# Key row, pair rows, table clearing, low parts, norm and counts rearranged in a graph-network kernel on one core

## The chip, the cores and the metric

The program runs on one core of a Trainium2 chip. The metric is the time of one execution on the device, in microseconds (us). A core has TensorE (PE, the matrix engine), VectorE (DVE), ScalarE (ACT), GpSimd (POOL) and SyncE (SP, which here only starts DMA transfers). Each runs its own list of instructions in order, and semaphores tie the lists together.

## What is computed

Two graph layers over 384 nodes of 1024 features, each followed by a residual and a layernorm. There are 6528 edges, with a kind for the first layer and one of 8 relations for the second.

```python
# layer 0: masked attention of 16 heads
q = x @ wq.T + bq
k = x @ wk.T + bk
v = x @ wv.T + bv
q2, k2, v2 = heads(q @ wiq.T + biq), heads(k @ wik.T + bik), heads(v @ wiv.T + biv)
mask = jnp.full((N, N), -jnp.inf)
mask = mask.at[src, dst].set(softplus(type_w)[edge_type - 1])   # the last edge wins; the diagonal gets w[3] where empty
attn = softmax(einsum('hnd,hmd->hnm', q2, k2) * scale + mask[None])
x = layernorm(x + out @ wo.T + bo)                               # out = attn @ v2
# layer 1: relations and a gate
u = x @ root + bias
for r in range(8):
    sums = segment_sum(x[src] * (edge_type == r)[:, None], dst, n)
    cnt = segment_sum(edge_type == r, dst, n)
    u = u + (sums / jnp.maximum(cnt, 1.0)[:, None]) @ weight[r]
z = concatenate([u, x], axis=1) @ w_gate + b_gate
x = layernorm(x + jnp.tanh(u) * z + x * (1.0 - z))
```

## The kernel before

**Units.** All weights are cut into 144 units of 128 x 1024 (512 KB). Units 0 to 23 are q, k, v; 24 to 39 the second projections of q and k; 40 to 47 that of v; 48 to 55 WO; 56 to 63 root; 64 to 127 the relations; 128 to 143 the gate. SP loads each into a ring of four places (`raw`). Every product is made of three matmuls of high and low parts: ACT copies `raw` to `w_hi`, and `raw - w_hi` becomes `w_lo` on DVE (`next_lo`) for the early units or on POOL (`split_lo`) for most of the later ones. PE waits on `lo_split` for a unit and gives `unit_done` back, which frees the place for a later unit's `w_hi`. From WO on a unit is three row tiles (`n_tile`, node tiles t = 0, 1, 2).

**The tables.** The edges are held as 51 columns of 128. DVE makes rows of integers from them (pair = source and target, place = pair and relation, kind). POOL stores the pair row and the place row to memory and broadcasts both to all partitions (`key_a`, `key_b`, `key_c`), PE turns the rows into columns (`cols`), and in every unit from 4 on DVE compares one column group with the broadcast row (`find_group`, line 857) to learn which edge is the last or first of its pair or place, and how many there are. From that come the targets `place_at` of 51 indirect DMAs that POOL issues one after the other for counts (`send_count`, line 498), and of 26 and 25 for the mask (`send_mask`, line 474; `send_late`, line 486). Each waits for the landing of the one before of its kind. The tables lie in memory, are cleared beforehand (counts by SP behind the raw loads 4 to 11, the mask tables by POOL), and are loaded when done: the mask before the softmax, the counts as `a_hi` (4.7 MB) before root.

**Attention.** For each of 24 groups of score tiles DVE adds the mask and makes the row minimum (`logits`, line 928, with `sm`), ACT takes the exponential, DVE inverts the sum, POOL scales (`prob`, line 519), PE transposes (line 1170) and multiplies with v. In the same loop PE does WO units 48 to 51, whose low parts are made by POOL after the sixth probability group. In front of the first group POOL sends ten counts alone (`ALONE`), and one behind most of the groups.

**Norm and root.** WO's last two units run tile by tile, so that each tile's norm can begin: statistics on DVE (`norm_stats`), `inv_std` on POOL (lines 538, 541), `apply_norm` on ACT (line 692), transposes on PE (`turn_x1`, line 1271). PE then sums the counts of each relation with ones (`count`, three matmuls, line 1283), ACT takes them off (`take_counts`, line 705), and DVE checks that all stay under 4096 (`counted`, line 1022) and makes all reciprocals at once (line 1037). All eight counts lie between the first root tiles. Each engine reads `counted` as a register to choose between two forms of the relations loop. ACT makes the high parts of root's units 60, 61 and 62 one behind the other, each as soon as its place in the ring is free (`unit_done`), and then waits for `counted`.

## Time and profile before

| | |
|---|---|
| median of 3 runs | 815.06 us (811.89 to 816.29) |
| the profiled execution | 812.02 us |
| its span in the trace | 810.2 us |
| mean granted clock of TensorE | 0.968 of full speed |
| PE busy | 760.2 us, 94% |
| POOL busy | 429.2 us, 53% |
| DVE busy | 366.1 us, 45% |
| ACT busy | 290.8 us, 36% |
| moved by DMA | 100.94 MB, mean 125 GB/s |

All times of the trace count from the start of the span. The rest of an execution, 1.8 us, lies around it. An engine's idle time is ended by a releaser, the last event that its next instruction waited for. Columns like `x40` are numbers of instructions.

### The profile page before, as it was taken

What the parts mean: (1) busy time and instruction counts of PE and PEld (TensorE: products, weight loads), DVE (VectorE), ACT (ScalarE), POOL (GpSimd) and SP (SyncE); (2) the same over time, 40 slices, a digit from 0 to 9 for tenths busy, and PEclk for the clock granted to TensorE, in tenths of its full rate; (3) what the DMA queues carried; (4) which work ended last, traced back from release to release, by engine and by line L of the source; (5) the groups of instructions that cost most, each with busy time, mean ns of one, the idle gap of its engine ahead of it and who ended that gap; (6) DMA issues with size and microseconds to landing.
All of it is one profiled execution on the core that took longest, in us unless ns stands there. A gap on an engine that the chain in (4) does not pass through costs nothing.

```text
span 810.2 us, 10669 instructions
## 1 busy us (share of the span) xinstructions
PE 760.2 (94%) x3743; PEld 657.6 (81%) x3743; DVE 366.1 (45%) x770; ACT 290.8 (36%) x452; POOL 429.2 (53%) x283
## 2 busy tenths in 40 slices
PE   7988999998787799979999999999999999999995
PEld 6988999996565578768788888888888888888874
DVE  5749997444336483279422222222222222222975
ACT  4424333333354584363233333322322333323422
POOL 4217888875368772625444444444444444435841
PEclk9998999999799799998999999999999999999998
DMA  8895455445310017604333333332222233334302
GB/s 309 322 420 159 139 133 141 127 131 136 98 7 1 1 14 295 258 33 157 109 103 102 104 104 104 104 104 104 103 93 94 99 104 104 104 105 131 124 32 78
DMA packets 34678, 100.94 MB, mean 125 GB/s; under 512 B 12121, under 2 KB 12123, under 8 KB 33878
## 3 DMA queue, kind: packets, MB, share of 16 engines
q1 hardware_dynamic: 24048, 91.24, 32.6%
q0 software_dynamic: 10256, 9.16, 5.7%
q8 instruction: 19, 0.31, 0.2%
q10 hardware_dynamic: 342, 0.13, 0.1%
q14 instruction: 13, 0.11, 0.0%
HBM read 92.93 MB, written 7.58 MB: 124 GB/s over the span
## 4 chain that ended last, share of the span: by engine, by line
PE 60%; DMA 16%; POOL 14%; issue 5%; DVE 3%; ACT 1%; SPq 0%; ACTq 0%; POOLq 0%; DVEq 0%
PE bank L1095 16%; PE bank L1097 16%; PE bank L1096 16%; DMA count_table<-found,place_at 8%; POOL count_table L498 5%; PE bank L1326 4%; PE bank L1323 4%; DMA key_b<-key_rows 3%; POOL mask_table L474 3%; POOL late_table L486 3%; DMA raw<-weights 3%; POOL w_lo L439 1%; PE bank L1170 1%; PE bank L1156 1%; DMA key_rows<-erow_f 1%
## 5 line engine op out<-in xcount | busy, mean ns | idle before, releaser
L439 POOL TENSOR_TENSOR w_lo<-raw,w_hi 128x1024 fp32r<-128x1024 f32 x97 | 240.0, 2497 | 234.7 <-ACT w_hi L595 183.1
L595 ACT ACTIVATE w_hi<-raw 128x1024 fp32r<-128x1024 f32 x104 | 110.0, 1058 | 218.3 <-PE bank L1097 198.9
L1097 PE MATMUL bank<-w_hi,mean_lo 128*128 128x512 f32 x384 | 150.7, 392 | 0.0
L1096 PE MATMUL bank<-w_lo,mean_hi 128*128 128x512 f32 x384 | 150.5, 392 | 0.0
L1095 PE MATMUL bank<-w_hi,mean_hi 128*128 128x512 f32 x384 | 149.5, 389 | 0.8 <-DVE mean_lo L1049 0.8
L1046 DVE TENSOR_TENSOR bank<-bank,rcount 128x384 f32<-128x384 f32 x64 | 36.2, 566 | 221.4 <-PE bank L1326 221.4
L498 POOL DMA_INDIRECT count_table<-found,place_at x51 | 86.8, 1701 | 48.6 <-DMA count_table<-found,place_at 31.6
L1097 PEld LDWEIGHTS bank<-w_hi,mean_lo 128*128 128x128 f32 x384 | 72.0, 188 | 15.2
L1095 PEld LDWEIGHTS bank<-w_hi,mean_hi 128*128 128x128 f32 x384 | 72.2, 188 | 14.8 <-DVE mean_lo L1049 1.2
L1096 PEld LDWEIGHTS bank<-w_lo,mean_hi 128*128 128x128 f32 x384 | 72.0, 188 | 13.8
L1095 PE MATMUL bank<-xt_hi,w_hi 128*128 128x384 f32 x192 | 66.4, 346 | 8.8 <-DVE w_lo L792 4.8
L1097 PE MATMUL bank<-xt_hi,w_lo 128*128 128x384 f32 x192 | 66.1, 344 | 0.0
L1096 PE MATMUL bank<-xt_lo,w_hi 128*128 128x384 f32 x192 | 66.0, 344 | 0.0
L1323 PE MATMUL bank<-a_hi,x1h_hi 128*128 (+1 forms) x192 | 64.8, 337 | 1.0 <-issue 1.0
L1326 PE MATMUL bank<-a_hi,x1h_lo 128*128 (+1 forms) x192 | 65.6, 342 | 0.0
L563 ACT ACTIVATE w_hi<-raw 128x1024 fp32r<-128x1024 f32 x40 | 42.2, 1059 | 64.9 <-PE bank L1097 59.6
L792 DVE TENSOR_TENSOR w_lo<-raw,w_hi 128x1024 fp32r<-128x1024 f32 x44 | 53.7, 1219 | 15.5 <-ACT w_hi L563 9.8
L1049 DVE TENSOR_TENSOR mean_lo<-bank,mean_hi 128x384 fp32r<-128x384 f32 x64 | 35.7, 558 | 40.2 <-ACT mean_hi L741 40.2
L1095 PEld LDWEIGHTS bank<-xt_hi,w_hi 128*128 128x128 f32 x192 | 37.6, 196 | 9.8 <-issue 9.8
L741 ACT ACTIVATE mean_hi<-bank 128x384 fp32r<-128x384 f32 x64 | 31.5, 492 | 38.8 <-DVE bank L1046 38.8
L474 POOL DMA_INDIRECT mask_table<-mask_value,place_at x26 | 30.7, 1179 | 25.5 <-DMA mask_table<-absent 17.2
L1096 PE MATMUL bank<-t_lo,w_hi 128*128 128x384 f32 x128 | 42.8, 334 | 0.0
(178 smaller groups left out, 1389.0 us busy)
## 6 DMA issues: line engine op xcount, KB each, us to landing
raw<-weights SPq DMA_DIRECT2D x144, 512.0 KB, 3.3
count_table<-nothing SPq DMA_DIRECT2D x8, 576.0 KB, 7.3
a_hi<-count_table SPq DMA_DIRECT2D x1, 4608.0 KB, 14.6
key_a<-key_rows POOLq DMA_DIRECT2D x2, 1536.0 KB, 16.7
key_b<-key_rows POOLq DMA_DIRECT2D x1, 1728.0 KB, 27.6
xt_raw<-x_t SPq DMA_DIRECT2D x4, 384.0 KB, 7.6
key_b<-key_rows POOLq DMA_DIRECT2D x1, 1536.0 KB, 14.8
x<-x_nat SPq DMA_DIRECT2D x1, 1536.0 KB, 6.5
```

Source lines behind the costliest of these rows:

```text
L439: g.tensor_tensor(w_lo[:, s], raw[:, s], w_hi[:, s], ALU.subtract).then_inc(lo_split, 1)
L474: g.indirect_dma_start(mask_table, bass.IndirectOffsetOnAxis(ap=place_at[:, c:c + 1], axis=0), mask_value[:, c:c + 1], None).then_inc(mask ...
L498: g.indirect_dma_start(count_table, bass.IndirectOffsetOnAxis(ap=place_at[:, EC + c:EC + c + 1], axis=0), found[:, EC + c:EC + c + 1], Non ...
L563: a.activation(w_hi[:, s], raw[:, s], ACT.Copy).then_inc(hi_split, 1)
L595: a.activation(w_hi[:, s], raw[:, s], ACT.Copy).then_inc(hi_split, 1)
L792: d.tensor_tensor(w_lo[:, s], raw[:, s], w_hi[:, s], ALU.subtract).then_inc(lo_split, 1)
L1046: d.tensor_tensor(bank[6 + b][:, 0:N], bank[6 + b][:, 0:N], rcount[:, bass.ds(r * N, N)], ALU.mult).then_inc(mean_scaled, 1)
L1095: mm(dst, l_hi, r_hi, start=start, stop=False)
L1096: mm(dst, l_hi, r_lo, start=False, stop=False)
L1097: return mm(dst, l_lo, r_hi, start=False, stop=stop)
L1323: mm(dst, x1h_hi[:, s], a_hi[:, m], start=s_ == 0, stop=False)
L1326: last = mm(dst, x1h_lo[:, s], a_hi[:, m], start=False, stop=s_ == NT - 1)
```

## The change

- The ten operations on the edge rows stand first on DVE. A key = pair x 16 + relation takes the place of the place row in the comparisons. POOL stores this one row as soon as it is made and broadcasts it once, in two pieces; ACT makes the pair rows from it (scale 1/16, to integers), in ten pieces inside units 2 to 10. Finds begin at unit 3.
- SP clears the mask tables and the counts (three, three and two behind raw units 5, 6 and 7). The diagonal's default comes by a DMA of 128 x 3 single elements.
- Lone counts: four. The low parts of WO units 48 to 51 are made by DVE in the probability loop. SP loads units 52 to 59 before `a_hi`.
- After the probabilities POOL does a count before each split of WO's last four units, two more counts, and then the splits of root alternating with `inv_std`; unit 58's low part is DVE's.
- WO's last three units run tile by tile, with the first transposes of x1 inside; root's first four units run tile by tile. The eight counts stand between the tiles of root's units 60 to 62, and ACT takes them off between its high parts.
- The maximum is made in two parts, and the reciprocals one relation at a time.

```diff
-FIND_FROM = 4
-ALONE = 10
+FIND_FROM = 3
+ALONE = 4
...
+WO_LAST = 3
...
+            load(RING, 0)
+            sp.dma_start(late_image, absent[:, :]).then_inc(late_cleared, 16)
+            sp.dma_start(mask_image, absent[:, :]).then_inc(mask_cleared, 16)
             for r in range(R):
-                load(RING + r, r % RING)
+                if r % 3 == 0:
+                    load(RING + 1 + r // 3, 1 + r // 3)
                 sp.dma_start(count_image[:, r * PAIRS:(r + 1) * PAIRS], nothing[:, :]).then_inc(count_cleared, 16)
-            with sp.Fori(1 + R // RING, U_WO // RING + 1) as i:
...
+            with sp.Fori(U_WO // RING + 1, U_ROOT // RING + 1) as i:
+                for j in range(RING):
+                    load(i * RING + j, j)
             sp.wait_ge(count_sent, 16 * EC)
             sp.dma_start(a_hi[:, :].bitcast(F32), count_image).then_inc(a_loaded, 16)
...
+            pool.wait_ge(rows_made, 1)
+            pool.dma_start(key_row[0, :].rearrange("(c p) -> c p", p=P), erow_f[:, 3 * P:4 * P]).then_inc(rows_stored, 16)
+            pool.wait_ge(rows_stored, 16)
+            at = 0
+            for row in keys:
+                pool.dma_start(row[:, :], key_row[0, at:at + row.shape[1]].partition_broadcast(P)).then_inc(keys_loaded, 16)
+                at += row.shape[1]
             pool.wait_ge(lo_split, FIRST_LO)
...
             for j in range(FIRST_LO, RING):
                 split_lo(j, j)
...
+            pool.wait_ge(mask_cleared, 16)
+            pool.wait_ge(diag_made, 1)
+            pool.dma_start(mask_diag, diag[:, :], allow_slow_non_contiguous=True).then_inc(diag_placed, 16)
...
-                if (g_ < EARLY or g_ % 2) and counted_to < EC:
+                if g_ < EARLY or g_ % 2:
                     send_count(counted_to)
                     counted_to += 1
-                if g_ == EARLY - 1:
-                    pool.wait_ge(lo_split, U_WO)
-                    for j in range(RING):
-                        split_lo(U_WO + j, j)
...
+            pool.wait_ge(lo_split, U_WO + RING)
+            for j in range(RING):
+                send_count(counted_to + j)
+                split_lo(U_WO + RING + j, j)
+            for c in range(counted_to + RING, EC):
+                send_count(c)
...
-            for t in range(NT):
-                inv_std(t)
-            for j in range(RING // 2, RING):
-                split_lo(U_ROOT + j, j)
+            split_lo(U_ROOT, 0)
+            inv_std(0)
+            split_lo(U_ROOT + 1, 1)
+            inv_std(1)
+            pool.wait_ge(lo_split, U_ROOT + 3)
+            split_lo(U_ROOT + 3, 3)
+            inv_std(2)
...
-            act.wait_ge(small_loaded, 48)
-            with act.Fori(0, 2) as i:
+            def take_pairs(n):
+
+                c0, c1 = (EARLY_GROUPS, LATE_GROUPS)[n % 2][n // 2]
+                for a0, a1 in ((c0, min(c1, 2 * KEY)), (max(c0, 2 * KEY), c1)):
+                    if a0 < a1:
+                        ins = split_pairs(a0, a1)
+                ins.then_inc(pairs_made, 1)
...
+            act.wait_ge(small_loaded, 32)
+            for j in range(KT):
+                take_tile(j, j)
+                split_next(0, j)
...
+                if j == FIND_FROM - 1:
+                    act.wait_ge(keys_loaded, 32)
+                    take_pairs(0)
+                if j >= FIND_FROM - 1:
+                    take_pairs(j - FIND_FROM + 2)
...
+                    if j < 2 * len(EARLY_GROUPS) - KT + FIND_FROM - 2:
+                        take_pairs(KT - FIND_FROM + 2 + j)
...
             apply_norm(0, slice(0, D), x1, x1_made)
+            split_unit(U_ROOT + 1)
             take_x1t(0)
-            for r in range(R // 2):
-                take_counts(r)
+            split_unit(U_ROOT + 2)
             apply_norm(1, slice(D, 2 * D), x1, x1_made)
+            split_unit(U_ROOT + 3)
             take_x1t(1)
...
             for u in range(U_ROOT + RING, U_REL - 1):
                 split_unit(u)
+                for r in range(3 * (u - U_ROOT - RING), min(3 * (u - U_ROOT - RING) + 3, R)):
+                    take_counts(r)
...
+            v.wait_ge(edges_loaded, 16)
...
+            after(d.tensor_scalar(erow_h[:, :], src_row, 7, None, ALU.logical_shift_right))
+            after(d.scalar_tensor_tensor(erow_a[:, :], src_row, float(PAIRS), dst_row, ALU.mult, ALU.add))
+            after(d.scalar_tensor_tensor(pair_f, erow_h[:, :], float(N - P * PAIRS), erow_a[:, :], ALU.mult, ALU.add))
+            d.scalar_tensor_tensor(key_f, pair_f, float(RELS), rel_row, ALU.mult, ALU.add).then_inc(rows_made, 1)
...
+                finds += [(C_PAIR, pair_row, C_PAIR, EARLY_GROUPS[n], mask_placed),
+                          (C_PAIR, pair_row, C_PAIR, LATE_GROUPS[n], late_placed),
+                          (C_PLACE, key_row_of, C_KEY, COUNT_GROUPS[n], count_placed)]
...
                 if 0 <= i < len(finds):
-                    key, row, group, placed = finds[i]
-                    find_group(key, row, group, sum(c1 - c0 for _, _, (c0, c1), _ in finds[:i]), placed)
+                    k, row, key, group, placed = finds[i]
+                    if row is pair_row:
+                        v.wait_ge(pairs_made, i // 3 * 2 + i % 3 + 1)
+                    find_group(k, row, key, group, sum(c1 - c0 for _, _, _, (c0, c1), _ in finds[:i]), placed)
...
+            for j in range(RING - 1):
+                next_lo(U_WO + j)
             take_v_lo(2)
+            next_lo(U_WO + RING - 1)
...
+            v.wait_ge(cnt_taken, R - 2)
+            after(d.tensor_reduce(most[:, 0:1], rcount[:, 0:(R - 2) * N], AX.X, ALU.max))
+            v.wait_ge(cnt_taken, R)
+            after(d.tensor_reduce(most[:, 1:2], rcount[:, (R - 2) * N:R * N], AX.X, ALU.max))
+            after(d.tensor_tensor(most[:, 0:1], most[:, 0:1], most[:, 1:2], ALU.max))
+            d.tensor_scalar(counted[:, :], most[:, 0:1], EXACT, None, ALU.is_lt).then_inc(counted_made, 1)
...
-            after(d.tensor_scalar(rcount[:, :], rcount[:, :], 1.0, None, ALU.max))
-            d.reciprocal(rcount[:, :], rcount[:, :]).then_inc(rc_made, 1)
...
+            def invert_count(r):
+
+                one = rcount[:, r * N:(r + 1) * N]
+                d.tensor_scalar(one, one, 1.0, None, ALU.max).then_inc(rc_made, 1)
+                v.wait_ge(rc_made, r * 2 + 1)
+                d.reciprocal(one, one).then_inc(rc_made, 1)
...
+            invert_count(0)
+            for r in range(R):
+                take_means(r)
+                if r + 1 < R:
+                    invert_count(r + 1)
...
+            pe.wait_ge(rows_made, 3)
+            pe.wait_ge(const_made, 6)
+            for n in range(4):
+                nc.tensor.transpose(bank[7][:, n * EC:(n + 1) * EC], erow_f[:, n * P:(n + 1) * P],
+                                    ident[0:EC, 0:EC]).then_inc(cols_turned, 1)
...
-            for k in range(4, KT - 2):
+            for k in range(4, KT - WO_LAST):
...
+            for t in range(NT):
+                for k in range(KT - WO_LAST, KT):
+                    if t == 0:
+                        pe.wait_ge(lo_split, U_WO + k + 1)
+                    last = n_tile(k % RING * UNIT, o_hi, o_lo, k * N, t, False, k == KT - 1)
+                    if t == NT - 1:
+                        last.then_inc(unit_done, 1)
+                        if k == KT - WO_LAST:
+                            turn_x1(0)
+                    elif k == KT - 1:
+                        last.then_inc(wo_summed, 1)
...
             for t in range(NT):
...
-                for k in range(2):
+                pe.wait_ge(x1t_ready, 2 * t + 2)
+                for k in range(RING):
                     if t == 0:
                         pe.wait_ge(lo_split, U_ROOT + k + 1)
...
+                    elif k == 0:
+                        turn_x1(t + 1)
+            pe.wait_ge(ones_made, 1)
+            counted_of = 0
+            for k in range(RING, KT - 1):
+                pe.wait_ge(lo_split, U_ROOT + k + 1)
+                for t in range(NT):
+                    last = n_tile(k % RING * UNIT, x1t_hi, x1t_lo, k * N, t, False, False)
+                    if t == NT - 1:
+                        last.then_inc(unit_done, 1)
+                    if counted_of == 0:
+                        pe.wait_ge(a_loaded, 16)
+                    for _ in range(2 if k == KT - 2 and t == 0 else 1):
+                        if counted_of < R:
+                            count(counted_of, False)
+                            counted_of += 1
```

On POOL, from the first clearing to the first mask placement, before:

```order
L443 DMA late_table<-absent 128x1152 [waits const_made,lo_split]
L439 TENSOR_TENSOR w_lo<-raw,w_hi 128x1024 [waits hi_split] x2
L449 DMA key_rows<-erow_f 51x128 [waits rows_made]
L449 DMA key_rows<-erow_f 51x128
L455 DMA key_a<-key_rows 128x3072 [waits rows_stored]
L455 DMA key_b<-key_rows 128x3072
L455 DMA key_c<-key_rows 128x384
L459 DMA mask_table<-absent 128x1152 [waits absent_made]
L455 DMA key_a<-key_rows 128x3072
L455 DMA key_b<-key_rows 128x3456
L474 DMA mask_table<-mask_value,place_at 147584x1 [waits mask_cleared,mask_placed,value_made]
```

and after:

```order
L468 DMA key_row<-erow_f 51x128 [waits rows_made]
L472 DMA keys_a<-key_row 128x3072 [waits rows_stored]
L472 DMA keys_b<-key_row 128x3456
L465 TENSOR_TENSOR w_lo<-raw,w_hi 128x1024 [waits hi_split,lo_split]
L465 TENSOR_TENSOR w_lo<-raw,w_hi 128x1024 [waits hi_split]
L479 DMA mask_table<-diag 128x3x1 [waits diag_made,mask_cleared]
L494 DMA mask_table<-mask_value,place_at 147584x1 [waits diag_placed,mask_placed,value_made]
```

The key row goes ahead of POOL's two low parts, three broadcasts are gone, and both clears have left POOL.

On POOL, from the end of the probabilities to the norm (L498 and L518 are counts, L439 and L465 low parts, L538 to L556 the norm), before:

```order
L519 TENSOR_SCALAR prob_67<-prob_67,sm 128x384
L498 DMA count_table<-found,place_at 1179776x1 [waits count_sent]
L529 UNCONDITIONAL_BRANCH
L439 TENSOR_TENSOR w_lo<-raw,w_hi 128x1024 [waits hi_split] x4
L529 REGISTER_ALU
L529 COMPARE_AND_BRANCH
L439 TENSOR_TENSOR w_lo<-raw,w_hi 128x1024 [waits hi_split] x2
L538 TENSOR_TENSOR rstd<-vare,nhalf 128x1 [waits var_made]
L541 TENSOR_TENSOR shift<-negmean,rstd 128x1 [waits rstd_made]
L538 TENSOR_TENSOR rstd<-vare,nhalf 128x1 [waits var_made]
L541 TENSOR_TENSOR shift<-negmean,rstd 128x1 [waits rstd_made]
```

and after:

```order
L518 DMA count_table<-found,place_at 1179776x1 [waits count_sent,lo_split]
L465 TENSOR_TENSOR w_lo<-raw,w_hi 128x1024 [waits hi_split]
L518 DMA count_table<-found,place_at 1179776x1 [waits count_sent,count_placed]
L465 TENSOR_TENSOR w_lo<-raw,w_hi 128x1024 [waits hi_split]
L518 DMA count_table<-found,place_at 1179776x1 [waits count_sent]
L465 TENSOR_TENSOR w_lo<-raw,w_hi 128x1024 [waits hi_split]
L518 DMA count_table<-found,place_at 1179776x1 [waits count_sent]
L465 TENSOR_TENSOR w_lo<-raw,w_hi 128x1024 [waits hi_split]
L518 DMA count_table<-found,place_at 1179776x1 [waits count_sent] x2
L465 TENSOR_TENSOR w_lo<-raw,w_hi 128x1024 [waits hi_split]
L553 TENSOR_TENSOR rstd<-vare,nhalf 128x1 [waits var_made]
L556 TENSOR_TENSOR shift<-negmean,rstd 128x1 [waits rstd_made]
```

Counts now stand before each of WO's last four splits, and two more, with root's first split, before the first `rstd`.

On ACT, in root (L563 and L581 are high parts, L705 and L750 counts taken off, L725 the register load), before:

```order
L699 ACTIVATE x1t_hi<-bank 128x4x128 [waits x1_turned] x2
L705 ACTIVATE rcount<-bank 128x384 [waits cnt_summed] x4
L692 ACTIVATE x_93<-x_93,shift,rstd 128x1024 [waits shift_made]
L563 ACTIVATE w_hi<-raw 128x1024 [waits raw_loaded2,unit_done]
L699 ACTIVATE x1t_hi<-bank 128x4x128 [waits x1_turned] x2
L563 ACTIVATE w_hi<-raw 128x1024 [waits raw_loaded3,unit_done]
L720 ACTIVATE x1h_hi<-x_93 128x3072
L563 ACTIVATE w_hi<-raw 128x1024 [waits raw_loaded0,unit_done]
L563 ACTIVATE w_hi<-raw 128x1024 [waits raw_loaded1,unit_done]
L563 ACTIVATE w_hi<-raw 128x1024 [waits raw_loaded2,unit_done]
L725 TENSOR_LOAD counted [waits counted_made]
```

and after:

```order
L737 ACTIVATE x_92<-x_92,shift,rstd 128x1024 [waits shift_made]
L744 ACTIVATE x1t_hi<-bank 128x4x128 [waits x1_turned] x2
L762 ACTIVATE x1h_hi<-x_92 128x3072
L581 ACTIVATE w_hi<-raw 128x1024 [waits raw_loaded0,unit_done]
L750 ACTIVATE rcount<-bank 128x384 [waits cnt_summed] x3
L581 ACTIVATE w_hi<-raw 128x1024 [waits raw_loaded1,unit_done]
L750 ACTIVATE rcount<-bank 128x384 [waits cnt_summed] x3
L581 ACTIVATE w_hi<-raw 128x1024 [waits raw_loaded2,unit_done]
L750 ACTIVATE rcount<-bank 128x384 [waits cnt_summed] x2
L769 TENSOR_LOAD counted [waits counted_made]
```

The counts stood before `x1h_hi`; now three, three and two of them stand between the high parts of root's units 60, 61 and 62 and the register load.

## Rows read from the trace of the kernel before

**Rows 1.** The page: busy time of the matrix engine, share, instructions.

```profile
PE 760.2 (94%) x3743; PEld 657.6 (81%) x3743; DVE 366.1 (45%) x770; ACT 290.8 (36%) x452; POOL 429.2 (53%) x283
```

**Rows 2.** Waits of PE: engine, line, releaser: us in total, times, longest.

```profile
PE bank L1170 <- POOL prob L519: 12.9, 6, 5.4
PE bank L1156 <- DVE sm L928: 7.6, 2, 5.8
PE bank L1095 <- DVE w_lo L792: 4.8, 1, 4.8
PE bank L1095 <- DVE x1t_lo L1003: 2.5, 1, 2.5
PE bank L1271 <- ACT x L692: 2.0, 2, 1.7
PE bank L1095 <- POOL w_lo L439: 1.9, 1, 1.9
```

**Rows 3.** Windows: us; busy by engine; PEclk, DMA share, GB/s last.

```profile
62.78:69.60 6.82, 6.01 (x19) 6.04 (x20) 6.40 (x28) 3.34 (x5) 5.60 (x5) 0.50 0.48 153
202.72:209.55 6.83, 4.64 (x14) 3.53 (x15) 2.13 (x5) 1.73 (x5) 2.91 (x2) 0.50 0.53 154
240.27:247.10 6.83, 5.71 (x24) 4.18 (x25) 4.34 (x12) 2.57 (x5) 5.78 (x8) 0.50 0.14 3
264.16:274.40 10.24, 5.99 (x22) 4.08 (x23) 1.28 (x3) 2.71 (x7) 8.77 (x12) 0.50 0.08 0
330.70:337.00 6.30, 4.36 (x20) 3.54 (x20) 0.00 (x0) 2.83 (x3) 6.30 (x3) 1.00 0.43 150
363.15:369.98 6.83, 5.37 (x13) 4.22 (x14) 6.08 (x8) 3.29 (x2) 3.50 (x2) 0.50 0.54 177
```

**Rows 4.** DVE's timeline at the start (start us, us, instruction, idle before).

```profile
6.83 0.96 DVE L797 TENSOR_TENSOR xt_lo<-xt_raw,xt_hi 128x768 fp32r<-128x768 f32 x1 [5.50 <-ACT xt_hi L579]
...
15.11 5.59 DVE L808 SCALAR_TENSOR_TENSOR erow_f<-erow_h,erow_a 51x128 f32<-51x128 int32 x1
20.74 0.28 DVE L811 SCALAR_TENSOR_TENSOR erow_a<-erow_i 51x128 f32<-51x128 int32 x1
```

**Rows 5.** POOL's timeline; in the last row DMA issues, us to landing.

```profile
29.15 0.58 POOL L455 DMA_DIRECT2D key_a<-key_rows  x1 [5.41 <-DMA key_rows<-erow_f]
...
62.06 1.62 POOL L498 DMA_INDIRECT count_table<-found,place_at  x1 [8.49 <-DVE place_at L868]
...
188.66 1.57 POOL L498 DMA_INDIRECT count_table<-found,place_at  x1 [1.28 <-DMA count_table<-found,place_at]
...
count_table<-found,place_at POOLq DMA_INDIRECT x51, 3.3
```

**Rows 6.** The same table, 40 to 60 us.

```profile
40.00:60.00 20.00, 18.59 (x106) 17.98 (x104) 8.01 (x31) 3.40 (x5) 2.38 (x2) 1.00 1.01 420
```

**Rows 7.** Timelines of ACT and POOL in root; tile `rcount` (ns min/median/max).

```profile
348.27 1.24 ACT L692 ACTIVATE x<-x,shift,rstd 128x1024 f32<-128x1024 f32 x1 [5.99 <-POOL shift L541]
...
376.95 1.06 ACT L563 ACTIVATE w_hi<-raw 128x1024 fp32r<-128x1024 f32 x1 [3.02 <-PE bank L1097]
...
378.09 2.39 POOL L439 TENSOR_TENSOR w_lo<-raw,w_hi 128x1024 fp32r<-128x1024 f32 x1 [0.68 <-ACT w_hi L563]
...
L705 ACT ACTIVATE rcount<-bank x8: 490/491/498, 351.3 to 359.3; 128x384 f32<-128x384 f32 x8
...
L1037 DVE RECIPROCAL rcount<-rcount x1: 19352/19352/19352, 371.6 to 371.6; 128x3072 f32<-128x3072 f32 x1
```

**Rows 8.** DVE's timeline at the mask.

```profile
197.36 1.36 DVE L907 SCALAR_TENSOR_TENSOR mask_kept<-mask_late,mask 128x1152 f32<-128x1152 f32 x1 [7.23 <-DMA mask_late<-late_table]
...
201.41 2.49 DVE L792 TENSOR_TENSOR w_lo<-raw,w_hi 128x1024 fp32r<-128x1024 f32 x2
```

**Rows 9.** POOL's timeline among the probabilities.

```profile
253.18 1.59 POOL L498 DMA_INDIRECT count_table<-found,place_at  x1 [1.05 <-DMA count_table<-found,place_at]
254.23 9.91 POOL L439 TENSOR_TENSOR w_lo<-raw,w_hi 128x1024 fp32r<-128x1024 f32 x4
```

212 lines of the change are left out of this document (81 added, 131 removed).

## The prediction

> **What bounds the kernel now.** I read the page first: TensorE (PE) is busy for 94% of the span [rows 1]. So other engines matter only where PE waits for them, and I went on to the view of PE's waits [rows 2]. Each row names the last releaser, the sum, the count and the longest wait. Six rows hold most: 12.9 us for POOL's probabilities, 7.6 for DVE's softmax step (`sm`), 4.8 for a weight low part by DVE, 2.5 and 2.0 for the norm, 1.9 for a POOL low part. The third view is the table of windows with the granted clock [rows 3]: behind most waits TensorE runs at 0.50, which is 1.2 of its 2.4 GHz, so a wait costs its length and then half of PE's busy time in the slow stretch. The last views are timelines of DVE, POOL and ACT around each wait, and the DMA share [rows 4 to 9]. The frame: the profiled execution took 812.02 us, its span 810.2; the median of three runs is 815.06, or 3.04 more. I work out a gain on the trace and take it off the median. About 0.5% (4 us) is what a measurement of this kernel can tell from no change.
>
> **A, the start.** VectorE now makes ten edge-row operations before the first x and weight low parts. One of them, undisturbed, took 0.28 us [rows 4]; ten are 2.8. The landing of the edges is not in the trace; their DMA goes out with that of the first x piece, whose low part DVE starts at 6.83 [rows 4], so I take 6. The row work ends near 8.9, and x's first low part slips 2 us behind it; but DVE idles over a microsecond between that part and the next step, which takes up the rest. I take 0.8 us lost, plus 0.1 for a fourth transpose: **-0.9** (0 to -3, the whole row work in front).
>
> **B, the keys.** Now: two key rows are stored, five broadcasts (6.7 MB) issued from 29.15 [rows 5], and DVE sits until the last has landed, so that PE waits 4.8 [rows 2] and then runs 62.78 to 69.60 at half clock, 6.0 us busy, of which half is lost [rows 3]. After: one row, stored when the fourth row operation ends, two broadcasts of half the bytes issued near 13 and landed before 30. The cover is DMA capacity: 40 to 60 us already shows 420 GB/s at a share of 1.01 [rows 6]. Up to raw unit 8 there are 1.6 MB of x, 4.7 of weights, 5.9 of clears (now early) and 3.3 of keys, 15.5 MB; at 0.42 MB per us from 6 to 8 us on, unit 8 lands near 42. PE needs it about 44: a start near 11 and 8 units of 4.1, the pace at which ACT's high parts follow each other (1.06 + 3.02 of idle [rows 7]). So the margin is 2 us and the wait goes: 4.85 + 3.0 = **+7.8** (bounds 3 to 8). The pair rows move to ScalarE, ten pieces of about 0.7 us (by 1.06 for 1024 columns [rows 7]), where ACT waits for PE in every unit: nothing. If that cover goes, 7 us of ACT is spread over ten units.
>
> **C, the mask.** The first count is sent at 62.06 [rows 5] and the 26th at 188.66 [rows 5], so a trio of mask, late and count placements takes 126.6 / 25 = 5.1 us, POOL's pace. In the new order the finds begin at unit 3 and follow raw units 7 and 8, so the first count goes at 50.4: the chain is 11.7 earlier. PE itself is 6.9 earlier (A + B), so the mask comes 4.8 earlier against PE. Now DVE waits until 197.36 for the mask, and three mask operations and two low parts follow (to 203.9) before the first `sm`, and PE is 5.8 late [rows 2, 8]. That leaves 1.0: 4.8 gained, plus half of the 4.64 busy at 0.50 [rows 3], less 0.2 to 1.1 for what the shorter waits still cost: **+6** (0 to 9).
>
> **D, lone counts.** Ten counts stand alone in front of the first probability, four after. Of the 12.9 us on probabilities 4.5 belong to that lag, with a slow stretch (5.71 busy, 2.85 lost [rows 3]), 7.35 in all. But four WO low parts move onto DVE inside the loop, 1.25 each [rows 8], in front of the `v_lo` and `pt_lo` that PE awaits: 4.9 taken back. **+2.5** (0 to 4).
>
> **E, POOL's four splits in the loop.** They hold POOL for 9.91 us [rows 9], and 8.4 of the 12.9 stand behind them, followed by 264.16 to 274.40 at half clock, 5.99 busy [rows 3]. Gone: 8.4 + 2.6 = **+11** (8 to 11). SP also loads WO's second half and root's first units before the 4.7 MB load of `a_hi`, which ends the 1.9 us wait (counted in F).
>
> **F, WO's second half.** POOL now alternates a count and a split. In the trace one such pair took from 253.18 (the count's issue) to 257.0 (254.23 + 9.91, less three splits of 2.39), about 4.1 with hand-overs [rows 7, 9]. PE takes units 53, 54, 55 tile by tile, 1.4 apart. I get waits of 0.7 (the first split, if DVE's bias additions hold it up once by 1.2), 2.8 and 2.7: 6.2.
>
> **G, the norm.** Counts 49 and 50 (the second waits until the first has landed, 3.3 [rows 5] and hand-over, 3.9) and split 56 stand ahead of the first `inv_std`. From the last split: 3.9 + 1.6 + 2.4 + 0.8 + ACT's 1.24 [rows 7] = 9.9, while PE reaches the transposes of x1 after five tiles of 1.4 (a unit of 4.1 in three), 6.9. Wait 3.0. Root's first four units run tile by tile between the transposes; two evictions that PE must wait out there, 0.49 each [rows 7], add 0.95.
>
> **H, counts inside root.** On ScalarE the high part of unit 61 now stands behind three count evictions, the last of which follows the end of unit 60. PE then waits for 0.49 (eviction) + 1.06 (w_hi) + 2.39 (POOL) [rows 7] + 0.25 of hand-overs = 4.2. Unit 62 is the same: 4.2. Unit 63's high part waits for `counted`, that is eviction, two reductions on DVE and a register load, and then 3.5 more: 1.6 late after the 1.0 of issue that stands in either kernel. Now ACT makes these parts a ring ahead, so all this is new. Queued behind the waiting evictions are only w_hi; POOL and PE wait for those.
>
> F to H: 6.2 + 3.0 + 0.95 + 4.2 + 4.2 + 1.6 = 20.1 of waits, and 8 for five slow stretches at 1.6 each (existing ones cost 1.7 to 3.4 [rows 3]). Removed: waits of 2.5, 2.0 and 1.9 [rows 2] and half of 5.37 at 0.50 [rows 3], 9.1. Net **-19** (-12 to -26). The reciprocal in eight parts, 19.35 / 8 = 2.4 each [rows 7], runs in a relation's 41 us: nothing; uncovered it would be 2.4 once.
>
> **Sum:** -0.9 + 7.8 + 6 + 2.5 + 11 - 19 = +7.4. On the trace 804.6; on the median **807.7 us**. The bounds do not all fall together; I put the forecast's own range at 802 to 813.
>
> **The rivals.** *R1, the clock stays up.* After the 1.9 us wait for POOL's low part the stretch 330.7 to 337 shows 1.00 [rows 2, 3]. If the new waits of F to H behave so, 8 us come back: 799.7. Against: the 2.5 us wait of the norm was followed by 0.50 from 363.15. *R2, slower: the clears crowd out the weights.* If unit 8 lands after 44, PE stops at units 7 to 9. At 47 that is 3 us and a slow stretch of 3.4, and the mask chain, which follows those units, gains nothing against PE: 807.7 + 6.4 + 6 = 820.1. For it: a saturated DMA and a margin of 2 us; against: the weights are asked for between the clears. *R3, the mask comes no earlier against PE* (the change does not do what it says): the trio's pace, not the keys, sets it, or grows. C is 0: 813.7. *R4, VectorE and POOL shut each other out.* One DVE operation took 5.59 us while POOL's two splits ran, another of its form 0.28 [rows 4]. If the four low parts that move to DVE hold up the probabilities by their own 1.25 each, D and E lose 4.9: 812.6. For it: that row; against: POOL's four splits in the loop ran at 2.48 each, near the 2.39 of one alone [rows 7, 9].
>
> The Trainium skill, page "SBUF — State Buffer", section "Who interferes with whom", says that a VectorE instruction with two SBUF inputs contends with a GpSimd instruction that reads SBUF, for a port pair that they share under an exclusive lock. By that rule the time would be that of R4. The row of 5.59 us agrees with it; no row shows how often low parts and probabilities would meet.
>
> **How the numbers follow.** Forecast 0.45, R1 0.18, R2 0.17, R3 0.12, R4 0.08. Faster by over 0.5% (under 811): R1 and four fifths of the forecast, 0.55. Slower (over 819.1): R2 with a little of R3, 0.18. The rest, 0.27, lies within 0.5%. The range 798 to 821 leaves out about a quarter of R1 and of R2 and the far ends of the bounds, under 0.2 together.
>
> **What would show it.** Right: no wait behind a key near 59 and full clock there; the first count near 50; the wait before the first `sm` about 1 us; none behind POOL splits among the probabilities; in root two PE waits of about 4 us whose releaser is POOL's w_lo, each behind a count eviction and a w_hi on ACT. Wrong: PE waits at units 7 to 9 for raw data (R2), or root waits much under 4 us, by which the forecast is too high.

## The result and the profile after

The changed kernel takes 811.8 us at the median of 20 runs (808.86 to 814.23), the kernel before 813.36 (811.24 to 818.1, 20 runs); the ratio is 0.9968, 95% interval 0.9952 to 0.9983. By the ratio that is a gain of 2.6 us (1.4 to 3.9), by the medians of 1.6. Forecast were a gain of 7.4 and a time of 807.7, taken off the median of three runs, 815.06, which lies 1.7 above that of twenty. The profiled execution took 812.50 us, 0.48 more than that of before: the one of before happened to lie 1.3 us under its median, this one lies 0.7 above. So the two traces show a loss of 0.5 us where the runs show a gain of 1.6 to 2.6. The steps below are compared between these two traces, one execution each.

The page of the changed kernel, first lines (busy time by engine):

```profile
span 810.7 us, 10591 instructions
PE 762.1 (94%) x3744; PEld 659.7 (81%) x3744; DVE 377.4 (47%) x789; ACT 297.0 (37%) x464; POOL 421.5 (52%) x273
```

PE is busy for 1.9 us more than in [rows 1], and idle for 48.6 us where it was for 50.0. So most waits were moved, not removed. PE's waits in the changed kernel (releaser: us in total, times, longest):

```profile
PE bank L1152 <- POOL w_lo L465: 12.6, 6, 3.9
PE bank L1210 <- DVE sm L967: 7.0, 2, 5.6
...
PE bank L1379 <- issue: 4.1, 1, 4.1
PE bank L1224 <- DVE v_lo L956: 3.1, 1, 3.1
PE bank L1316 <- ACT x L737: 3.1, 1, 3.1
```

Against [rows 2], the 12.9 us on POOL's probabilities, the 4.8 us on the key and the norm's 2.5 are gone; the norm's other row has grown from 2.0 to 3.1. The wait for `sm` has stayed (7.6, now 7.0). New are 12.6 us for POOL's low parts in WO and root, where 1.9 stood, 4.1 us of "issue" where 1.0 stood, and 3.1 us for `v_lo` in the probability loop.

Where the time went shows best in PE's position at four points, as PE's timeline gives them (start, us, idle before). Before:

```profile
204.91 0.69 PE L1156 MATMUL bank<-t_hi 64*128 64x384 f32 x2 [5.81 <-DVE sm L928]
...
332.73 0.47 PE L1095 MATMUL bank<-w_hi,o_hi 128*128 128x512 f32 x1 [1.94 <-POOL w_lo L439]
...
394.27 0.44 PE L1323 MATMUL bank<-a_hi,x1h_hi 128*128 128x384 f32 x1 [1.03 <-issue]
...
724.43 0.50 PE L1095 MATMUL bank<-w_hi,mean_hi 128*128 128x512 f32 x1 [0.76 <-DVE mean_lo L1049]
```

After:

```profile
198.05 0.69 PE L1210 MATMUL bank<-t_hi 64*128 64x384 f32 x2 [5.64 <-DVE sm L967]
...
311.16 0.47 PE L1152 MATMUL bank<-w_hi,o_hi 128*128 128x512 f32 x1 [0.60 <-POOL w_lo L465]
...
392.30 0.69 PE L1379 MATMUL bank<-a_hi,x1h_hi 128*128 128x384 f32 x1 [4.08 <-issue]
...
725.16 0.50 PE L1152 MATMUL bank<-w_hi,mean_hi 128*128 128x512 f32 x1 [0.76 <-DVE mean_lo L1100]
```

The first row is the first step behind the mask: PE comes 6.9 us earlier. The second, WO's unit 52: 21.6 earlier. The third, the start of the relations: only 2.0 earlier, and behind it a slow stretch follows. The fourth, the next wait that both kernels have: the changed kernel stands 0.7 behind. So 21.6 us are won up to WO, and 22.3 given back between WO's second half and the first relation.

The granted clock of the changed kernel, in windows (PE busy first, PEclk third from the end):

```profile
62.78:69.60 6.82, 6.82 (x41) 6.82 (x40) 6.40 (x28) 2.88 (x4) 5.60 (x5) 1.00 0.55 154
...
320.10:323.07 2.97, 2.93 (x6) 1.84 (x6) 0.00 (x0) 0.00 (x0) 2.86 (x2) 0.50 0.57 175
334.46:340.14 5.68, 5.68 (x18) 4.81 (x19) 1.38 (x2) 3.20 (x5) 3.08 (x3) 0.50 1.11 477
368.79:374.27 5.48, 5.48 (x14) 4.51 (x15) 0.00 (x0) 0.49 (x1) 0.00 (x0) 0.50 0.31 99
381.26:384.51 3.25, 3.25 (x8) 2.67 (x9) 0.00 (x0) 0.00 (x0) 0.00 (x0) 0.50 0.49 161
392.30:398.17 5.87, 5.87 (x15) 5.05 (x16) 1.12 (x2) 0.55 (x2) 5.87 (x3) 0.50 0.65 194
```

The stretch at 62.78, at 0.50 in [rows 3], is now at 1.00. The five others follow the wait of 2.4 us in WO, the one for the norm, the two of root and the one before the relations, where [rows 3] had one stretch at 0.50; half of their 23.2 us of busy time is lost, 11.6 us.

### The profile page after: what moved, and what is told of

Its sections match the earlier page's. It is cut to its first block, busy times and chain, and to the rows that moved or that the text cites. A ratio compares the mean times of both kernels' runs of the same rounds, so it can differ in the third digit from the quotient of the medians.

```text
span 810.7 us, 10591 instructions
## 1 busy us (share of the span) xinstructions
PE 762.1 (94%) x3744; PEld 659.7 (81%) x3744; DVE 377.4 (47%) x789; ACT 297.0 (37%) x464; POOL 421.5 (52%) x273
## 4 chain that ended last, share of the span: by engine, by line
PE 59%; POOL 15%; issue 10%; DMA 8%; DVE 4%; ACT 2%; SPq 0%; ACTq 0%; POOLq 0%; DVEq 0%
PE bank L1152 16%; PE bank L1153 15%; PE bank L1154 15%; POOL count_table L518 6%; PE bank L1382 4%; PE bank L1379 4%; DMA raw<-weights 4%; POOL w_lo L465 3%; DMA count_table<-found,place_at 3%; POOL late_table L506 3%; POOL mask_table L494 3%; PE bank L1210 2%; PE bank L1224 1%; DVE w_lo L836 1%; DMA mask_late<-late_table 1%
## 5 line engine op out<-in xcount | busy, mean ns | idle before, releaser
L465 POOL TENSOR_TENSOR w_lo<-raw,w_hi 128x1024 fp32r<-128x1024 f32 x92 | 230.7, 2510 | 248.3 <-ACT w_hi L610 181.7
L518 POOL DMA_INDIRECT count_table<-found,place_at x51 | 89.9, 1764 | 36.1 <-DMA count_table<-found,place_at 21.8
L836 DVE TENSOR_TENSOR w_lo<-raw,w_hi 128x1024 fp32r<-128x1024 f32 x49 | 60.5, 1235 | 29.3 <-ACT w_hi L610 16.8
L581 ACT ACTIVATE w_hi<-raw 128x1024 fp32r<-128x1024 f32 x40 | 41.8, 1056 | 45.3 <-PE bank L1154 43.5
L1152 PE MATMUL bank<-w_hi,x1t_hi 128*128 128x512 f32 x96 | 40.5, 422 | 7.9 <-POOL w_lo L465 7.9
L539 POOL TENSOR_SCALAR prob<-prob,sm 128x384 f32<-128x384 f32 x48 | 33.0, 791 | 28.2 <-DVE sm L974 28.2
```

The source lines that it names most:

```text
L465: g.tensor_tensor(w_lo[:, s], raw[:, s], w_hi[:, s], ALU.subtract).then_inc(lo_split, 1)
L518: g.indirect_dma_start(count_table, bass.IndirectOffsetOnAxis(ap=place_at[:, EC + c:EC + c + 1], axis=0), found[:, EC + c:EC + c + 1], Non ...
L581: a.activation(w_hi[:, s], raw[:, s], ACT.Copy).then_inc(hi_split, 1)
L836: d.tensor_tensor(w_lo[:, s], raw[:, s], w_hi[:, s], ALU.subtract).then_inc(lo_split, 1)
L1152: mm(dst, l_hi, r_hi, start=start, stop=False)
```

## The experiments

The changed kernel was timed in one series only, that of the result. "Under the changed kernel" compares a median with its 811.8. The kernel before, timed with every experiment, had medians of 812.47 to 813.71, so such differences are good to about 1 us; the ratios are to the kernel before of the same series.

### The two waits in root

```diff
                 split_unit(u)
-                for r in range(3 * (u - U_ROOT - RING), min(3 * (u - U_ROOT - RING) + 3, R)):
-                    take_counts(r)
+            for r in range(R):
+                take_counts(r)
             act.wait_ge(counted_made, 1)
```

> The changed kernel, but ScalarE makes the high parts of root's units 60, 61 and 62 ahead of the eight count evictions instead of between them. Theory: the two PE waits of 3.94 and 3.95 us in root come from these high parts standing behind the evictions, and the half-clock stretches 367.45-374.27 and 381.10-384.51 from those waits; without them 7.9 + 2.7 + 1.6 = 12 us are gained, about 800 us at the median. The wait of 4.1 us before the relations stays, as the counted flag comes no earlier against PE. Rival: raw data behind the a_hi load, or POOL's low parts, are late anyway; then waits of 3 us or more stay in front of units 61 and 62 and the gain is under 4 us.

Measured: 798.08 us, ratio 0.9802 (0.9781 to 0.9824) to before, 13.7 us under the changed kernel. In the changed kernel ACT's and POOL's timelines show the chain:

```profile
364.88 0.49 ACT L750 ACTIVATE rcount<-bank 128x384 f32<-128x384 f32 x1 [1.43 <-PE bank L1340]
365.27 1.05 ACT L581 ACTIVATE w_hi<-raw 128x1024 fp32r<-128x1024 f32 x1
...
366.40 2.34 POOL L465 TENSOR_TENSOR w_lo<-raw,w_hi 128x1024 fp32r<-128x1024 f32 x1 [7.78 <-ACT w_hi L581]
```

The third count is taken off at 364.88, only then comes unit 61's high part, then POOL's low part until 368.74, and PE starts at 368.79. With the high parts ahead (PE's waits):

```profile
PE bank L1210 <- DVE sm L967: 6.9, 2, 5.7
PE bank L1152 <- POOL w_lo L465: 4.8, 4, 2.4
PE bank L1379 <- issue: 4.1, 1, 4.1
```

POOL's low parts cost 4.8 us, all in WO; both root waits are gone and none took their place in root. The theory holds, and this alone is five times the gain of the whole change.

### The flag before the relations

Against the kernel just shown, two counts instead of one stand behind the first two tiles of unit 61:

```diff
                         pe.wait_ge(a_loaded, 16)
-                    for _ in range(2 if k == KT - 2 and t == 0 else 1):
+                    for _ in range(2 if k == RING + 1 and t < NT - 1 else 1):
                         if counted_of < R:
```

> The kernel with all high parts of root ahead of the evictions (798.1 us), and the counts sit earlier: 1, 1, 1 behind the tiles of unit 60 and 2, 2, 1 behind those of unit 61, none in unit 62. The flag that says whether all counts are small is then made some 3 us before PE needs it. Theory: the 4.1 us in which PE waits for nothing the trace shows, ahead of the relations, is the flag: reductions on VectorE, then the register load on PE; with the flag early 1.0 us is left, as in the kernel before, and a slow stretch (3.4 us lost at most) goes: 4 to 6 us gained, about 793 us. Rival: it is the branch or the load of the instructions behind it; then the 4.1 us stays and the time is 798 us. Against both: two counts in a row wait for an eviction (0.5 us each).

Measured: 796.58 us (0.9786, 0.9767 to 0.9805), 1.5 us less; the intervals of the two ratios overlap, but the trace agrees: the wait fell from 4.1 to 2.6. That is the number of neither theory. The flag is made by DVE's last row; in the changed kernel, where PE resumes at 392.30:

```profile
387.26 0.15 DVE L1074 TENSOR_SCALAR counted<-most 128x1 int32<-128x1 f32 x1
```

and in this one (DVE, then PE):

```profile
373.86 0.15 DVE L1074 TENSOR_SCALAR counted<-most 128x1 int32<-128x1 f32 x1
...
378.66 0.69 PE L1379 MATMUL bank<-a_hi,x1h_hi 128*128 128x384 f32 x1 [2.58 <-issue]
```

From the flag's end to PE's first matmul are 392.30 - 387.41 = 4.9 us and 378.66 - 374.01 = 4.65 us. In the ten traces in which the flag comes 0.7 to 2.1 us before PE's last matmul ends, this distance is 4.4 to 5.0 us, while the wait that is seen goes from 2.6 to 4.2. So PE resumes some 4.7 us behind the flag, and matmuls queued ahead cover a part of that. With all counts taken two by two behind the tiles of unit 60 and the first of unit 61, in the last kernels below, the flag comes 4.8 us before PE's last matmul ends, and 0.5 us are left (0.6 in the other of these two kernels):

```profile
362.71 0.15 DVE L1077 TENSOR_SCALAR counted<-most 128x1 int32<-128x1 f32 x1
...
368.17 0.44 PE L1382 MATMUL bank<-a_hi,x1h_hi 128*128 128x384 f32 x1 [0.52 <-issue]
```

In the kernel before, the flag is ready 31 us ahead of the relations (363.36), and 1.0 us of issue is left all the same, so that rest is not the flag's. ACT and DVE, which read the same flag, are at work again 1.0 and 1.2 us behind it in the changed kernel (388.46 and 388.59), so on those two engines the register load and the branch take no more than that. The Trainium skill, page "Runtime: NRT & Kernel Launch", section "Instruction fetch mechanics", says that a taken branch to code outside the window that is loaded waits for a fetch of that code. That would fit a branch on PE over the other form of the relations loop; no row shows a fetch there, and no run was made to move that code, so what fills the 4.7 us stays open.

### The mask

```diff
                     send_late(LATE + c)
-                send_count(c)
+                if c < LATE - 4:
+                    send_count(c)
             pool.wait_ge(mask_sent, 16 * LATE)
...
             pool.dma_start(mask_late[:, :], late_image).then_inc(mask_loaded, 16)
-            for c in range(LATE, LATE + ALONE):
+            for c in range(LATE - 4, LATE + ALONE):
                 send_count(c)
```

> The changed kernel, but the last four of the 26 trios of mask, late and count placements have no count; these four counts come behind the mask loads with the four lone ones. Theory: POOL's pace of 5.1 us a trio sets when the mask is there; four trios become pairs of about 3.4 us, the mask loads go out near 176 instead of 183, the PE wait of 5.6 us before the first softmax step falls to about 0 and its half-clock stretch (2.8 us lost) goes: 7 to 8 us gained, about 804 us. The first probability comes later (near 210 instead of 206), which PE does not notice before 230. Rival: the wait is set by the loads of the mask or by VectorE's chain behind them; then it falls by less than 2 us. Second rival: the lone counts hold up the probabilities, and a wait for POOL's probabilities appears that costs what was won.

```diff
                 take_tile(u)
-                next_lo(u + RING)
+                if u < FIND_FROM or u - FIND_FROM >= len(finds):
+                    next_lo(u + RING)
                 if u == 0:
...
                     find_group(k, row, key, group, sum(c1 - c0 for _, _, _, (c0, c1), _ in finds[:i]), placed)
+                    next_lo(u + RING)
 
```

> The changed kernel, but VectorE does each unit's comparisons (finds) before that unit's next weight low part instead of behind it, so that the first mask placement no longer waits for raw unit 7. Theory: the start of the chain of placements counts too; the first count goes near 50.0 us instead of 53.3, the mask comes 3.3 us earlier, the PE wait of 5.6 us falls to 2.3: 3.3 us gained, about 808.5 us. Rival: the finds or POOL fall back to the same times later (the pace of units and trios), the mask comes within 1 us of where it was, and the time is the changed kernel's, 811.8 us.

Measured: 806.54 us (0.9896, 0.9866 to 0.9926) with four counts out of the trios (a trio is one mask, one late and one count placement), and 805.35 us (0.9886, 0.9864 to 0.9907) with the finds first: 5.3 and 6.5 us under the changed kernel. In the first the mask load goes out at 178.94 instead of 183.09 and the wait for the first `sm` falls from 5.6 to 1.84 us. The theory had the load near 176, no wait and 7 to 8 us: the load now waits 3.12 us for a mask placement to land. The longest wait is then that for the second `sm`:

```profile
178.94 0.58 POOL L529 DMA_DIRECT2D mask<-mask_table  x1 [3.12 <-DMA mask_table<-mask_value,place_at]
...
PE bank L1211 <- DVE sm L968: 3.9, 2, 2.1
```

The second gained twice what was expected, while its profiled execution, the longest of its six runs (810.53), still had 5.4 us of wait. A second execution:

> The kernel with the finds ahead of the low parts, looked at a second time: its timed runs gained 6 us on the changed kernel, while its one profiled run, the longest of six, still showed 5.4 us of wait before the first softmax step. Theory: POOL's pace differs from run to run, and in a usual run the mask is 2 to 4 us earlier against PE, so that this wait is 1 to 4 us. Rival: the wait is again above 5 us, and the gain of the timed runs lies elsewhere.

This execution took 806.14 us (POOL's timeline, then PE's wait):

```profile
51.11 2.35 POOL L518 DMA_INDIRECT count_table<-found,place_at  x1 [3.33 <-DVE place_at L905]
...
178.69 1.57 POOL L518 DMA_INDIRECT count_table<-found,place_at  x1 [1.11 <-DMA count_table<-found,place_at]
...
PE bank L1212 <- DVE sm L969: 3.6, 2, 2.1
```

The 26th count comes at 178.69, where the first execution had it at 181.28 from nearly the same start (51.11 and 50.91). The longest wait is 2.1, that for the first `sm` 1.55. So both are true: the start of the chain and POOL's pace set the wait, and the pace differs between two executions of one kernel, 127.6 and 130.4 us over 25 trios. In the changed kernel and the six runs that leave this part of it as it is, the chain starts at 53.1 to 54.7, 25 trios take 127.5 to 128.5 us, and PE waits 5.1 to 5.9 for the first `sm`; the kernel before took 126.6. The chain in the changed kernel (ACT, DVE, POOL, DVE):

```profile
40.46 1.06 ACT L610 ACTIVATE w_hi<-raw 128x1024 fp32r<-128x1024 f32 x1 [2.66 <-DMA raw<-weights]
...
41.63 1.22 DVE L836 TENSOR_TENSOR w_lo<-raw,w_hi 128x1024 fp32r<-128x1024 f32 x1 [3.17 <-ACT w_hi L610]
...
45.94 1.89 POOL L494 DMA_INDIRECT mask_table<-mask_value,place_at  x1 [22.48 <-DVE place_at L905]
...
53.31 1.61 POOL L518 DMA_INDIRECT count_table<-found,place_at  x1 [2.92 <-DVE place_at L905]
...
181.40 1.57 POOL L518 DMA_INDIRECT count_table<-found,place_at  x1 [0.68 <-DMA count_table<-found,place_at]
...
190.50 1.36 DVE L946 SCALAR_TENSOR_TENSOR mask_kept<-mask_late,mask 128x1152 f32<-128x1152 f32 x1 [7.07 <-DMA mask_late<-late_table]
```

Unit 7's raw data ends ACT's wait at 40.46. VectorE's low part, from 41.63, and then the finds stand behind it; the first mask placement goes at 45.94, the first count at 53.31, the 26th at 181.40.

### Low parts and lone counts in the probability loop

```diff
-            pool.wait_ge(lo_split, U_WO + RING)
+                if g_ == EARLY - 1:
+                    pool.wait_ge(lo_split, U_WO)
+                    for j in range(RING):
+                        split_lo(U_WO + j, j)
...
-            for j in range(RING - 1):
-                next_lo(U_WO + j)
...
-            next_lo(U_WO + RING - 1)
```

> The changed kernel, but the low parts of WO units 48 to 51 are made by POOL behind the sixth probability group again, as in the kernel before, instead of by VectorE. Theory: the move won 8.4 us of waits and 2.6 us of slow clock (E) and gave back VectorE's four low parts in front of what PE awaits (the two waits of 3.15 and 1.65 us and a slow stretch, 7 us at most); undone, PE waits again for POOL's probabilities, 8 us near 255, the waits of 3.15 and 1.65 us shrink, and the time is 3 to 5 us above the changed kernel: 815 to 817 us. Rival: the counts that no longer stand in front of the probabilities give POOL the room, PE hardly waits for the splits and the time is 5 us below the changed kernel.

Measured: 807.11 us (0.9913, 0.9893 to 0.9933), 4.7 us under the changed kernel: the rival holds. POOL's four splits take as long as in [rows 9], but the probabilities started at 206.38, 26 us earlier than before, and PE waits for no probability (POOL, then PE's waits):

```profile
206.38 1.16 POOL L539 TENSOR_SCALAR prob<-prob,sm 128x384 f32<-128x384 f32 x2 [2.91 <-DVE sm L977]
...
232.25 9.97 POOL L465 TENSOR_TENSOR w_lo<-raw,w_hi 128x1024 fp32r<-128x1024 f32 x4
...
PE bank L1224 <- DVE pt_lo L983: 1.1, 1, 1.1
PE bank L1224 <- DVE v_lo L959: 1.1, 1, 1.1
```

With the parts on VectorE the changed kernel shows what they cost (POOL, then DVE):

```profile
228.42 3.72 POOL L539 TENSOR_SCALAR prob<-prob,sm 128x384 f32<-128x384 f32 x2
...
228.79 4.43 DVE L836 TENSOR_TENSOR w_lo<-raw,w_hi 128x1024 fp32r<-128x1024 f32 x3 [0.85 <-ACT w_hi L581]
```

Three low parts in a row take 4.43 us ahead of `v_lo`, on which PE waits 3.1, and then 1.6 on `pt_lo`. The stretch behind (236.07 to 241.00, 4.93 busy) is at 0.50; with the parts on POOL the same waits are 1.1 each and the stretch (234.05 to 239.00) is at 1.00. POOL's two probabilities beside VectorE's low parts take 3.72 us; the other pairs of this trace take 1.15 to 1.71. The Trainium skill, page "SBUF — State Buffer", section "Who interferes with whom", says that a VectorE instruction with two SBUF inputs contends with a GpSimd instruction that reads SBUF. That row agrees with it.

```diff
-ALONE = 4
+ALONE = 10
...
-                if g_ < EARLY or g_ % 2:
+                if (g_ < EARLY or g_ % 2) and counted_to < EC:
...
+            assert counted_to == EC
...
-                send_count(counted_to + j)
...
-            for c in range(counted_to + RING, EC):
-                send_count(c)
```

> The changed kernel with ten lone counts again instead of four, so that all 51 are sent inside the probability loop as in the kernel before and none stands among WO's last splits or ahead of the norm; the low parts of units 48 to 51 stay on VectorE. Theory: it was the six lone counts, not the four splits, that put POOL behind in the kernel before; with them back the first probability starts near 226, PE waits for POOL's probabilities again (some 6 to 10 us with slow clock), and the waits of WO's second half and of the first norm (8 us and 4 us of slow clock) go: within 3 us of the changed kernel. Rival: with the splits gone from POOL the ten counts cost the probabilities nothing; then only the waits behind go and the time is about 800 us.

Measured: 806.59 us (0.9922, 0.9898 to 0.9946), 5.2 us under the changed kernel by the medians and 3.7 by the ratios, a little beyond the 3 that the theory allowed. With ten lone counts and no splits on POOL, the first probability starts at 224.16 and PE waits 8.7 us for them:

```profile
224.16 1.74 POOL L539 TENSOR_SCALAR prob<-prob,sm 128x384 f32<-128x384 f32 x2
...
PE bank L1222 <- POOL prob L539: 8.7, 3, 4.3
```

So ten lone counts make POOL late even without the splits. A part of the 8.7 us may be VectorE's: two pairs of probabilities beside its low parts take 3.61 and 2.64 us, where their neighbours take about 1.7; no run parts the two. The four splits cost PE no wait once POOL is on time. Taking either of the two edits back is faster than keeping both, for different reasons: without the move of the low parts VectorE's price goes, and without the move of the counts the waits in WO's second half (4.7 to 1.3), for the norm (3.1 to 1.3) and for `v_lo` and `pt_lo` (4.8 to nothing) shrink by 10.0 us together, more than the 8.7.

### Counts in WO's tail

```diff
-                if g_ < EARLY or g_ % 2:
+                if counted_to < EC:
...
-                send_count(counted_to + j)
...
-            for c in range(counted_to + RING, EC):
-                send_count(c)
+            assert counted_to == EC
```

> The changed kernel, but POOL sends one count behind every probability group until all 51 are sent, so that none stands between WO's splits or ahead of the norm. Theory: the waits for low parts in WO's second half (0.60 + 0.58 + 2.38 + 1.18 us) and the wait of 3.14 us for the first norm are made by these counts; all but the first 0.6 go, with two half-clock stretches (about 1.5 and 2.8 us lost): 11 us gained, about 801 us. Rival: counts behind every group delay the probabilities, whose pair and count take 2.75 us of POOL and 3.3 us of landing in a group of about 4 us; then PE waits for POOL's probabilities inside the loop and the gain is under 4 us or a loss.

Measured: 816.95 us (1.0038, 1.0014 to 1.0063), slower than the kernel before by 0.4%. PE's waits:

```profile
PE bank L1150 <- POOL w_lo L465: 9.1, 4, 3.9
PE bank L1222 <- POOL prob L539: 7.7, 4, 3.1
```

WO's waits shrink to 1.3 of the 9.1 (root holds the rest), and 7.7 us for probabilities appear in the loop. The rival holds. The other way is to spread the counts, against the kernel with root's high parts ahead:

```diff
+            load(U_ROOT + RING, 0)
+            load(U_ROOT + RING + 1, 1)
...
-            with sp.Fori(U_ROOT // RING + 1, U_REL // RING) as i:
-                for j in range(RING):
-                    load(i * RING + j, j)
+            load(U_ROOT + RING + 2, 2)
+            load(U_ROOT + RING + 3, 3)
...
-            for j in range(RING):
-                send_count(counted_to + j)
-                split_lo(U_WO + RING + j, j)
-            for c in range(counted_to + RING, EC):
-                send_count(c)
+            send_count(counted_to)
+            split_lo(U_WO + RING, 0)
+            split_lo(U_WO + RING + 1, 1)
+            send_count(counted_to + 1)
+            split_lo(U_WO + RING + 2, 2)
+            split_lo(U_WO + RING + 3, 3)
+            send_count(counted_to + 2)
...
+            send_count(counted_to + 3)
...
+            send_count(counted_to + 4)
+            send_count(counted_to + 5)
+            assert counted_to + 6 == EC
```

> The kernel with all high parts of root ahead of the evictions (798.1 us), and on POOL the last six counts are spread: one before unit 52's split, one behind 53's, one behind 55's, one behind 56's, two behind the first norm; SP loads units 60 and 61 before a_hi. Theory: a count before every split makes the waits for the low parts of units 53 to 55 (0.59 + 2.40 + 1.19 us), and the two counts and the split ahead of the first norm make the wait of 3.2 us; with the slow stretches behind them (1.5 and 2.8 us lost) 10 to 11 us are gained: 787 to 788 us. Rival: a_hi, which comes 2 us later while PE comes 8 us earlier, takes the wait over in front of the first count, and half or more of the gain is gone.

Measured: 798.28 us (0.9802, 0.9784 to 0.9821), the same as without. Waits for WO's low parts fell from 4.8 to 2.9, that for the first norm from 3.2 to 1.1, and the second norm now waits 4.8 behind the two counts (PE's waits):

```profile
PE bank L1323 <- ACT x L744: 5.9, 2, 4.8
...
PE bank L1159 <- POOL w_lo L466: 2.9, 3, 1.6
```

On POOL the two counts and a low part now stand between the first `inv_std` and the second. It is not `a_hi` that took over, as the rival had it, but the next norm.

### Together

What paid, in one kernel: root's high parts first, four counts out of the trios, the finds first and the low parts on POOL, each by the edit shown, and the counts in pairs from unit 60 on (against the line of the section on the flag):

```diff
-                    for _ in range(2 if k == RING + 1 and t < NT - 1 else 1):
+                    for _ in range(2):
```

> What the runs so far point to, together: high parts of root ahead of the evictions, the counts two by two behind the tiles of units 60 and 61 (the flag about 5 us before PE needs it), the low parts of units 48 to 51 on POOL, the finds ahead of the low parts, and four counts moved from the trios behind the mask. Theory: the gains come from different places and add up: 797 - 1.5 to 4 (flag) - 4.5 (low parts) - 6 (mask), about 783 to 786 us; no wait over 2.5 us before the first softmax step, none over 2 us ahead of the relations. Rival: the two shares of the mask (finds and deferred counts) overlap and the eight lone counts hold up the probabilities behind POOL's splits; then 790 us or more.

Measured: 785.77 us (0.9663, 0.9636 to 0.9690), within the theory's 783 to 786. Then the last count behind the first norm:

```diff
-            for c in range(counted_to + RING, EC):
-                send_count(c)
+            send_count(counted_to + RING)
...
+            send_count(EC - 1)
+            assert counted_to + RING + 2 == EC
```

> The kernel of all these edits, and of the two counts ahead of the first norm the last one is moved behind it on POOL. Theory: the first norm no longer waits for the landing between two counts; the PE wait for it (3.1 us in the changed kernel, 1.3 to 2.4 where POOL makes the low parts) shrinks by 1 to 3 us, and a_hi comes 2 us later without being waited for: 1 to 4 us under the kernel without this edit. Rival: as when two counts were moved there, the wait moves to the second norm or to a_hi, and the time is the same within 1 us.

Measured: 784.64 us (0.9652, 0.9626 to 0.9678), 28 us under the kernel before (812.47 beside it). The last edit's own 1.1 us lies within the intervals. The longest waits left are these:

```profile
PE bank L1156 <- POOL w_lo L465: 6.1, 4, 2.5
PE bank L1156 <- DVE w_lo L834: 3.5, 1, 3.5
PE bank L1228 <- POOL prob L540: 3.3, 2, 2.6
```

## Why the prediction missed

The step that failed is C, "the mask comes 4.8 earlier against PE": it came 0.2 earlier. Two terms of F to H were mis-sized as well: the slow clock behind the waits (8 forecast, 11.6 measured) and the wait ahead of the relations (1.6 added, 3.1 measured).

- **A** (-0.9) and **B** (+7.8) held: PE stood 6.7 us earlier at the mask (192.4 for 199.1, the starts of its waits), forecast 6.9. The margin of B was thinner than it was put. 15.5 MB at 0.42 MB per us from 6 to 8 on give 43 to 45, not "near 42", and ACT got unit 8's data at 44.49. PE was later than assumed as well: it began unit 7 at 43.02, 0.2 us after that unit's low part was done (42.85), and does not wait at units 7 to 9 in the changed kernel's trace. R2 did not come; three of the later executions show waits of 1.3 to 1.5 us there.
- **C** (+6) failed. VectorE's mask operations start at 190.50 for 197.36, PE's wait at 192.4 for 199.1, and the first wait fell from 5.8 to 5.6. The chain started at 53.3, not 50.4, since raw unit 7 held VectorE to 41.6, and 25 trios took 128.1 us instead of 126.6. This is R3, which had a chance of 0.12 and a time of 813.7 us. The experiments show both terms at work: an earlier start and fewer counts in the trios each shorten this wait. Why the trios took 1.5 us longer than in the one trace of before stays open.
- **D** and **E** (+13.5): 13.4 were won, up to the start of the wait before unit 52 (from 6.7 + 0.2 = 6.9 to 20.2; the 21.6 above stand behind that wait, which F counts). But the sum was right and the split between them was not, which is luck. The 8.4 us put to POOL's four splits needed the lag of the lone counts: with four lone counts the same splits on POOL cost no wait, and moving them to VectorE was a loss of 4.7 us. (E's 2.6 of slow clock should be 3.0, half of 5.99.) R4's contention recurred in single rows, but D and E together did not lose its 4.9.
- **F** (6.2): 4.7 measured. **G** (3.0): 3.1; the 0.95 for two evictions between the root tiles did not show. **H**: 3.94 and 3.95 for 4.2 each, by the path that was forecast. But the third wait, forecast at 1.6 on top of 1.0 by a late low part, was 4.1 and another thing, the way from the flag to PE.
- **Slow clock behind F to H**: put at 1.6 a stretch, 8 in all; 11.6 measured, 2.3 a stretch. R1 was wrong for this kernel: each of its five waits above 2 us there was followed by half clock. Such a wait does not always do that: in the last kernel PE waits 2.39 and 2.49 us in WO, and the stretches behind (314.45 to 318.00 and 318.60 to 322.00) are at 1.00. F to H cost net 21.0, not 19.

The sum on the traces: 6.7 + 0.2 + 13.4 - 21.0 = -0.7, against +7.4. C is 5.8 of the difference of 8.1, F to H 2.0. Between the medians the miss is smaller, 4.8 to 5.8.

## What to carry to other kernels

A high part or a copy that one engine makes for another should not stand behind an eviction for which that engine must wait until the consumer is nearly through; here work that could be done a ring ahead went first, and the evictions behind it. A wait that shifts with two chains is forecast from both of their starts and paces, and a chain of dependent transfers can have a pace that varies between executions. Before a lag is put down to the longest instruction in front of it, look at what made the engine late already.

## What was not expected

PE's first matmul came 4.4 to 5.0 us behind a flag that it reads as a register, in ten traces, and 0.5 to 0.6 us of wait were left where the flag came 4.8 us before the last queued matmul ended. And of two executions of one kernel, equal at the start, the placement chain ended 2.6 us apart, and the two executions differ by 4.4 us; how much of that is the chain's is not shown.
